# Expert kernel on one core: end stage with VectorE adding the expert rows and ScalarE summing squares, and a drain with six PSUM banks for folds

**Trace summary.** One profiled execution on the slowest core, in us unless ns is written; L12 is line 12 of the kernel. 1 busy time (PEld: TensorE's weight loads), 2 busy tenths in 40 slices (PEclk: granted clock), 3 DMA queues, 4 the chain that ended last, 5 costly groups with the idle time before them and its releaser, 6 DMA issues. The chain is left out here.

```text
span 856.7 us, 16114 instructions
## 1 busy us (share of the span) xinstructions
PE 681.1 (80%) x4656; PEld 494.1 (58%) x4682; DVE 607.7 (71%) x1658; ACT 440.4 (51%) x804; POOL 260.6 (30%) x310
## 2 busy tenths in 40 slices
PE   5998489898999999999878877999978999992000
PEld 4784347474655656474647655877766877771000
DVE  5836978798889888897977653666664666662884
ACT  2224374748455564738463425656664656652133
POOL 2001011307153442516063320323321323322662
PEclk9899799999999999999989887999997999997555
DMA  4503315254535363538255322322393222203922
GB/s 124 188 0 106 70 57 101 70 123 150 124 112 112 118 131 105 122 120 215 83 150 188 112 73 78 98 71 72 100 381 125 92 81 74 82 34 109 309 74 98
DMA packets 81779, 99.16 MB, mean 116 GB/s; under 512 B 7728, under 2 KB 71867, under 8 KB 81596
## 3 DMA queue, kind: packets, MB, share of 16 engines
q1 hardware_dynamic: 65308, 68.81, 24.8%
q0 software_dynamic: 16416, 29.67, 14.6%
HBM read 62.42 MB, written 33.68 MB: 112 GB/s over the span
## 5 line engine op out<-in xcount | busy, mean ns | idle before, releaser
L1648 POOL DMA_INDIRECT scratch_ys<-ye,place x78 | 77.8, 997 | 206.4 <-DVE place L1758 134.5
L52 PE MATMUL down<-words,h_s_e 128*128 x936 | 110.8, 274 | 9.4 <-DVE yb L1768 9.2
L52 PE MATMUL bank<-words 128*128 128x512 bf16 (+1 forms) x566 | 107.7, 344 | 9.2 <-DVE words L946 7.5
L52 PE MATMUL up<-xe_s,words 128*128 128x256 bf16 x936 | 112.2, 278 | 3.0 <-DVE xe_s L1784 1.3
L52 PEld LDWEIGHTS down<-words,h_s_e 128*128 128x128 bf16 x936 | 88.5, 97 | 30.2 <-issue 17.7
L52 PEld LDWEIGHTS up<-xe_s,words 128*128 x936 | 90.3, 99 | 21.8 <-issue 9.7
L52 PE MATMUL bank<-mlp_w,shared 128*128 128x256 bf16 x768 | 88.1, 276 | 2.4 <-DVE shared L921 2.4
L460 POOL DMA_INDIRECT scratch_zs<-rows,pos x64 | 74.3, 1161 | 48.5 <-DVE pos L1033 29.7
L52 PE MATMUL bank<-xn_s,mlp_w 128*128 128x512 bf16 x369 | 83.8, 381 | 5.6 <-DVE xn_s L720 4.6
L52 PEld LDWEIGHTS bank<-words 128*128 128x128 bf16 x576 | 55.4, 98 | 56.1 <-DVE words L946 9.1
L52 PEld LDWEIGHTS bank<-mlp_w,shared 128*128 128x128 bf16 x768 | 75.8, 99 | 13.9 <-DVE shared L921 2.9
(11 more groups left out here) (238 smaller groups left out, 1240.6 us busy)
## 6 DMA issues: line engine op xcount, KB each, us to landing
xr<-scratch_zs SPq DMA_DIRECT2D x39, 264.0 KB
words<-scratch_ys SPq DMA_DIRECT2D x16, 514.0 KB, 8.8
scratch_abel<-staged SPq DMA_DIRECT2D x8, 514.0 KB, 3.6
abel_all<-scratch_abel SPq DMA_DIRECT2D x8, 514.0 KB
x_in<-in_x SPq DMA_DIRECT2D x8, 512.0 KB, 5.0
words<-in_out_b_row SPq DMA_DIRECT2D x8, 512.0 KB, 3.4
x_res<-in_mlp_b_row SPq DMA_DIRECT2D x8, 512.0 KB, 3.6
words<-in_x POOLq DMA_DIRECT2D x8, 512.0 KB, 7.6
```

The costliest lines, as they stand in the source:

```text
L52: last = nc.tensor.matmul(dst, lhs(a, k), rhs(b, k), start=start and n == 0, stop=stop and n == total - 1)
L1648: nc.gpsimd.indirect_dma_start(out=ys_dram[:, :], out_offset=bass.IndirectOffsetOnAxis(ap=place[:, k, s:s + 1], axis=0), in_=ye[:, k % 2, ...
```

**Old kernel.**

- median of 3 runs: 858.12 us (856.52 to 861.2)
- profiled execution's own time: 858.49 us
- its span: 856.7 us
- PE busy: 681.1 us (80%)
- DVE busy: 607.7 us (71%)
- ACT busy: 440.4 us (51%)
- POOL busy: 260.6 us (30%)
- mean granted TensorE clock: 0.914

**Computes.**

```python
xn = (x - mu) * rsqrt(var + EPS) * ln_gamma + ln_beta
abel_out = gelu(xn @ abel_w + abel_b)
logits = xn @ moe_gate_w + moe_gate_b
topw, topi = top_k(logits, 2); topw = softmax(topw)
h = gelu(xn @ ew1[e] + eb1[e])
moe_out = sum over the two chosen e of w[e] * (h @ ew2[e] + eb2[e])
for i in range(3):
    moe_out = moe_out @ expm(gens[i])          # folded into ew2 ahead of the experts
gate = sigmoid(concatenate([abel_out, moe_out]) @ gc_w + gc_b)
mixed = abel_out * (1 - gate) + moe_out * gate
out = layernorm(x + x + mixed)                 # eps 1e-5, no weight or bias
```

**Patch.** In the end stage VectorE adds the two expert rows of every batch itself, the sum of each mixed row comes out of the mixing instruction, ScalarE sums the squares of the row less its mean, and VectorE turns them into variances; normalising a batch comes after the squares of the next. In the drain the folds from `m = 16` on use six banks in turn, with waits that go back six products instead of four; dot products and sums of the last batch are done per 128 tokens between the copies of the logits; the last norm is split ahead of `norm3_rows`, two chunks of `mlp_up` come ahead of `turn4`, and tails of weights, GELU tails, heads and the last exponential stand in another order. The declarations of buffers and semaphores are left out below.

```diff
-        FOLD = (0, 1, 5, 4)
+        def fold_bank(m):
+
+            return bank[(0, 1, 5, 4)[m % 4] if m < 4 * FC else (6, 7, 0, 1, 5, 4)[(m - 4 * FC) % 6]]
 
...
                     act.wait_ge(fold_done, m + 1)
-                    nc.scalar.activation(w2_s[:, 0, m * DG:(m + 1) * DG], bank[FOLD[m % 4]][:, 0:DG], ACT.Copy)\
+                    nc.scalar.activation(w2_s[:, 0, m * DG:(m + 1) * DG], fold_bank(m)[:, 0:DG], ACT.Copy)\
                         .then_inc(w2_head, 1)
...
             z4_heads(LAST - 1)
-            gelus(LAST, range(2, HC - 1))
+            gelus(LAST, range(2, HC))
             branch_gelus(LAST - 1)
-            gelus(LAST, (HC - 1,))
             gap_exps(LAST - 1)
...
             branch_gelus(LAST)
-            w2_heads((3,))
             nc.scalar.preload_act_table_set("natural_log_exp_and_others")
             gap_exps(LAST)
-            w2_heads(range(4, NE))
+            w2_heads(range(3, NE))
 
...
                     dve.wait_ge(w2_head, m + 1)
-                    nc.vector.tensor_tensor(w2_s[:, 1, at], bank[FOLD[m % 4]][:, 0:DG], w2_s[:, 0, at], ALU.subtract)\
+                    nc.vector.tensor_tensor(w2_s[:, 1, at], fold_bank(m)[:, 0:DG], w2_s[:, 0, at], ALU.subtract)\
                         .then_inc(w2_tail, 1)
...
 
-            def logit_rows(j):
+            def logit_rows(j, beside=lambda n: None):
                 for n in range(TT):
...
                     nc.vector.tensor_copy(logits[:, n], branch_bank(j, n)[:, D:TW]).then_inc(lg_r, 1)
+                    beside(n)
                 dve.wait_ge(lg_r, 2 * TT * j + TT)
...
 
-            def dots(j):
+            def dots(j, ns=range(TT)):
                 wait(dve, part_r, TT * j)
-                for n in range(TT):
+                for n in ns:
                     dve.wait_ge(gelu_r, TT * j + n + 1)
...
 
-            def sums(j):
+            def sums(j, ns=range(TT)):
 
                 wait(dve, abx_stored, 16 * j)
-                for n in range(TT):
+                for n in ns:
                     nc.vector.scalar_tensor_tensor(abx[:, n], v[:, n], rs3[:, 0, n:n + 1], abel[j % 2][:, n, 0:D],
...
 
-            w1_tails((1,))
+            def picked_of(j):
+                tops(j)
+                top_indices(j)
+                top_floats(j)
+                one_hots(j)
+                picks(j)
+
+            def dot_and_sum(n):
+                dots(LAST, (n,))
+                sums(LAST, (n,))
+
+            norm2_split(LAST)
             norm3_rows(LAST - 1)
-            norm2_split(LAST)
-            w1_tails(range(2, 6))
-            routed(LAST - 1, LAST)
+            w1_tails((1, 2))
+            gelu_tail(LAST, 0)
+            gelu_tail(LAST, 1)
+            w1_tails((3,))
+            gelu_tail(LAST, 2)
+            gelu_tail(LAST, 3)
+            z4_tails(LAST - 1)
+            w1_tails((4,))
+            gelu_tail(LAST, 4)
+            gelu_tail(LAST, 5)
+            w1_tails((5,))
+            gelu_tail(LAST, 6)
+            gelu_tail(LAST, 7)
+            logit_rows(LAST - 1)
+            picked_of(LAST - 1)
+            dots(LAST - 1)
             sums(LAST - 1)
...
             w2_tails((2,))
-            logit_rows(LAST)
-            tops(LAST)
-            top_indices(LAST)
-            top_floats(LAST)
-            one_hots(LAST)
-            picks(LAST)
+            logit_rows(LAST, dot_and_sum)
+            picked_of(LAST)
             count_on(LAST)
...
             places(LAST)
-            w2_tails((3,))
-            dots(LAST)
-            sums(LAST)
-            w2_tails((4,))
+            w2_tails((3, 4))
 
...
             link(nc.vector.tensor_scalar(tef[:, :], tef[:, :], float(NE - 1), None, ALU.min))
+            w2_tails((5,))
             link(nc.vector.tensor_copy(tile_expert[:, :], tef[:, :]),
...
 
-            w2_tails(range(5, NE))
+            w2_tails(range(6, NE))
 
...
                         pe.wait_ge(pos_r, LAST)
-                    wait(pe, w2_tail, m - 3)
+                    if m < 4 * FC:
+                        wait(pe, w2_tail, m - 3)
+                    elif m >= 4 * FC + 2:
+                        pe.wait_ge(w2_tail, m - 5)
                     for k in range(KC):
-                        last = nc.tensor.matmul(bank[FOLD[m % 4]][:, 0:DG], w2t[:, k * FE + c * P:k * FE + (c + 1) * P],
+                        last = nc.tensor.matmul(fold_bank(m)[:, 0:DG], w2t[:, k * FE + c * P:k * FE + (c + 1) * P],
                                                 turnmat[:, k], start=k == 0, stop=k == KC - 1)
...
             turn2(LAST)
+            mlp_up(LAST, range(0, 2))
             turn4(LAST - 1, BATCHES)
-            mlp_up(LAST, range(0, HC - 1))
+            mlp_up(LAST, range(2, HC))
             branch(LAST - 1, BATCHES)
-            mlp_up(LAST, (HC - 1,))
             mlp_down(LAST, (0,))
...
             def rstd(b):
-                pool.wait_ge(mv_r, TT * b + TT)
+                pool.wait_ge(ve_r, b + 1)
                 wait(pool, res_r, TT * (b - 1))
-                nc.gpsimd.tensor_tensor(rs[:, b % 2], mv[:, b % 2, :, 1], eps_t[:, :], ALU.add).then_inc(ve_r, 1)
-                pool.wait_ge(ve_r, b + 1)
-                nc.gpsimd.tensor_tensor(rs[:, b % 2], rs[:, b % 2], neg_half[:, 0:TT], ALU.pow).then_inc(rs_r, 1)
-
-            def add_both(b):
-                pool.wait_ge(got_in[b], 32)
-                wait(pool, diff_r, b - 1)
-                pool.wait_ge(both_r, b)
-                nc.gpsimd.tensor_tensor(both[:, b % 2], got[:, b, 0], got[:, b, 1], ALU.add)\
-                    .then_inc(both_r, 1)
+                nc.gpsimd.tensor_tensor(rs[:, b % 2], ve[:, b % 2], neg_half[:, 0:TT], ALU.pow).then_inc(rs_r, 1)
 
             over_tiles(pool, send)
-            add_both(1)
             for b in range(BATCHES):
-                if b + 2 < BATCHES:
-                    add_both(b + 2)
                 rstd(b)
...
 
+            def spreads(b):
+                act.wait_ge(mean_r, b + 1)
+                wait(act, ve_r, b - 1)
+                wait(act, spread_r, TT * b)
+                for n in range(TT):
+                    nc.scalar.activation(square[:, n], mix[:, b % MIX, n], ACT.Square,
+                                         bias=less_mean[:, b % 2, n:n + 1], accum_out=spread[:, b % 2, n:n + 1])\
+                        .then_inc(spread_r, 1)
+
             def finished(b):
...
                     gates_of(b + 1)
-                finished(b)
+                spreads(b)
+                if b > 0:
+                    finished(b - 1)
+            finished(BATCHES - 1)
 
...
             def differ(b):
-                if b == 0:
-                    dve.wait_ge(got_in[0], 32)
-                    nc.vector.tensor_tensor(both[:, 0], got[:, 0, 0], got[:, 0, 1], ALU.add).then_inc(both_r, 1)
-                dve.wait_ge(both_r, b + 1)
+                dve.wait_ge(got_in[b], 32)
                 wait(dve, mix_r, TT * (b - 1))
                 wait(dve, gate_r, b - 1)
-                nc.vector.tensor_tensor(diff[:, b % 2], both[:, b % 2], abel[:, b], ALU.subtract).then_inc(diff_r, 1)
+                nc.vector.tensor_tensor(diff[:, b % 2], got[:, b, 0], got[:, b, 1], ALU.add).then_inc(both_r, 1)
+                dve.wait_ge(both_r, b + 1)
+                nc.vector.tensor_tensor(diff[:, b % 2], diff[:, b % 2], abel[:, b], ALU.subtract).then_inc(diff_r, 1)
 
...
                     nc.vector.scalar_tensor_tensor(mix[:, b % MIX, n], diff[:, b % 2, n, 0:D], gate[:, b, n:n + 1],
-                                                   abx[:, b, n], ALU.mult, ALU.add).then_inc(mix_r, 1)
-                for n in range(TT):
-                    dve.wait_ge(mix_r, TT * b + n + 1)
-                    nc.vector.bn_stats(st[:, par, n], mix[:, b % MIX, n]).then_inc(st_r, 1)
+                                                   abx[:, b, n], ALU.mult, ALU.add,
+                                                   accum_out=total[:, par, n:n + 1]).then_inc(mix_r, 1)
                 wait(dve, shift_r, b - 1)
-                for n in range(TT):
-                    dve.wait_ge(st_r, TT * b + n + 1)
-                    nc.vector.bn_aggr(mv[:, par, n], st[:, par, n]).then_inc(mv_r, 1)
+                wait(dve, spread_r, TT * (b - 1))
+                dve.wait_ge(mix_r, TT * b + TT)
+                nc.vector.tensor_scalar(less_mean[:, par], total[:, par], -1.0 / D, None, ALU.mult).then_inc(mean_r, 1)
+
+            def variances(b):
+                dve.wait_ge(spread_r, TT * b + TT)
+                wait(dve, rs_r, b - 1)
+                nc.vector.tensor_scalar(ve[:, b % 2], spread[:, b % 2], 1.0 / D, EPS, ALU.mult, ALU.add).then_inc(ve_r, 1)
 
             def shifts(b):
-                par = b % 2
                 dve.wait_ge(rs_r, b + 1)
-                nc.vector.scalar_tensor_tensor(shift[:, par], mv[:, par, :, 0], -1.0, rs[:, par], ALU.mult, ALU.mult)\
-                    .then_inc(shift_r, 1)
+                wait(dve, res_r, TT * (b - 1))
```

(16 more changed lines are left out.)

**Outcome.** Faster: a run takes 4.2% less time than it did.

The kernel takes 822.64 us (median of 4 runs, 822.21 to 823.88) against 859.29 us before: ratio 0.9578, 95% interval 0.9547 to 0.961, or 36.7 us less. The profiled execution's span fell by 36.3 us, from 856.7 to 820.4.

The account below looks back on a forecast made before the run. The prediction took two stretches, end stage and drain, to be bound by chains of waits, not one engine's total work. It summed 858.1 - 9 (end stage) - 8 (folds) - 3 (earlier up products) = 838 us, range 829 to 848.

Parts of the forecast that it names:

- Mixes without contention: End stage, VectorE: four mixes fall from 3.75 to 1.67 us without GpSimd's additions, taking away 2.1 us of contention.
- 5.4 us a batch in the end stage: End stage: batches follow at 5.4 us instead of 7.73, ScalarE carrying some 5.1 us; net gain about 9 us.
- Folds, 8 us: Drain: two more banks and reordered VectorE and ScalarE work let folds run nearly unbroken, gaining about 8 us.
- Start of the drain, 3 us: Drain: splitting the last norm first starts TensorE's up products at about 431 instead of 435.24; 3 us kept.
- The rival, activation tables in turn: ScalarE: two table loads a batch, 20 us in all, late weights eating the drain's gain: about 863 us; slower 0.02.
- the end stage's 9 us: Net gain forecast for the end stage, from batches at 5.4 us instead of 7.73.
- the drain's 11: Drain gains forecast together: 8 us from nearly unbroken folds and 3 us from earlier up products.

**Why the prediction was right in direction and too small in size.**

The forecast was faster, 838 us with a range of 829 to 848; the kernel takes 822.6, below the range: 20 us were forecast and 36.7 came. The main cause of the outcome is what was forecast, in two halves of equal weight, and each was larger than forecast; what failed is the size of three terms. End stage, 18.4 us less from the first addition to the end: GpSimd's additions no longer hold VectorE up (with this alone changed in the kernel before, VectorE adding the rows, the stage goes from 66.84 to 56.07 us), and the statistics have left VectorE (the rest, to 48.42 us). Drain, 18.0 us less: TensorE no longer stops between folds and no longer runs behind each stop at half its clock.

- **Mixes without contention.** It was argued that the four instructions that mix a batch fall from 3.75 to 1.67 us once GpSimd does not add. Right: they take 1.7 us after (0.48 each, one starting every 0.41), and 1.67 with only the additions moved. With the additions put back on GpSimd in the kernel after, one batch further ahead, a 128x4 VectorE instruction took 2.31 us instead of 0.16 beside an addition of 2.34, and the end stage 60.24 us. The Trainium skill, "SBUF — State Buffer", section "SBUF: two separate sides", says that GpSimd and a VectorE instruction with two SBUF inputs share one port pair as an exclusive lock, which whoever starts first keeps for the whole instruction. The traces agree both ways: 2.31 us for 0.16, and 1.99 us for GpSimd's power of 1.02.
- **5.4 us a batch in the end stage.** This term was mis-sized and is the largest part of the miss. A batch takes 4.57 us at most (from the first to the last mixes 30.1 us, against 37.8 forecast). The sum let gates wait behind normalisations and variances behind squares, and took squares at up to 2.9 us. In the trace four squares take 2.0 us, since the accumulator read of 0.19 us overlaps the next square, and VectorE waits for nothing in the steady turns: it is bound by its own add 1.23, difference 1.23 and mixes 1.7, and ScalarE has the previous batch's squares done in time. Of such a turn of 4.57 us VectorE is busy for 4.40 and ScalarE for 4.23, where the forecast had given ScalarE 5.1. That is 7.7 us of the 9.4 us by which the end stage was underestimated; the last mixes to the end, forecast at 14.5 us, took 12.9, which is 1.6 more.
- **Folds, 8 us.** Mis-sized, 12.1 measured. Four PSUM banks held back the products that fold the second weights, and two of these folds waited 3.59 and 4.44 us for VectorE. The forecast quoted that they also stretch, to 6.75 and 6.25 us from 3.64, but its 8 us are the two waits alone. The stretch adds 5.7 us, which makes 13.75; the kernel after has a new wait of 1.03 us for the last batch's picks and 0.22 us for tails. The size of the stretch differs between executions: with the drain as before and only the additions moved, the waits were 3.58 and 4.25 us and the folds took 5.15 and 5.39 us, by which the 12.1 would be 9.4. That the stretch goes with the waits, stretches of the kernel before show (columns: the stretch, its us, then busy us and instructions of PE, PEld, DVE, ACT, POOL, granted clock, DMA share, GB/s).

```profile
484.50:488.20 3.70, 0.11 (x2) 0.07 (x1) 1.72 (x9) 1.75 (x3) 0.00 (x0) 0.91 0.00 0
488.20:491.50 3.30, 3.30 (x8) 2.65 (x9) 3.30 (x15) 0.39 (x1) 2.40 (x3) 0.50 0.16 56
```

  TensorE stands nearly idle for 3.7 us, and the next eight products run at 0.50 (1.2 GHz). In the kernel after, the folds from there on run at 1.00 (2.4 GHz). The Trainium skill, "TensorE: Matmul & The Clock Gate", section "What's actually happening", has the array fall to half its clock when idle and regain it through activity; the trace agrees in its two levels. With four banks alone put back in the kernel after, the way from the first fold to the last tail took 6.3 us more, with only the old order of tails and copies 6.9 us more: both parts were needed.
- **Start of the drain, 3 us.** Mis-sized low, 5.9 measured, and for another reason than given. The forecast kept 3 of 4.2 us by which the up products (the MLP's first product) start earlier, a discount without a worked reason. They did start 4.6 us earlier, but the first twelve ran at a granted clock of 0.50, and with the old early order alone put back in the kernel after, some 1.8 of 6.0 us come from there: 0.5 us at the start of the branch, and a chunk of up products of 1.3 us that is already done. The other 4.1 us is a term that the sum did not have: in the old order TensorE waits 2.40 us for the GELU of the last up chunk, and the 48 products behind take 7.08 us instead of 5.40. Both stood in the trace of the kernel before. So 3 us of 5.9 looks half right, but the mechanism that it named gave less than that.
- **The rival, activation tables in turn.** It was feared that squares and sigmoid reload ScalarE's tables twice a batch, 20 us in all, for 863 us. It did not happen: the kernel after has one table load of 1.28 us for the end stage, ahead of the first gate, as before. The 863 was no sum of its terms either: with the end stage's 9 us kept, the drain's 11 lost and 20 us of loads it would be 869.

**What to carry to other kernels.**

When a wait on TensorE is removed, count what runs behind it too, and what idle time lies just ahead: a wait of 1.53 us, close behind one of 1.03 that was there anyway, cost 4.5 us, because the fold behind it took 6.65 us instead of 3.72. A start that comes 4.6 us earlier is not yet a gain of 4.6: follow it to the next wait, and see what is left of it there. Additions given to an idle GpSimd are not free where VectorE works on two SBUF operands: 2.35 us there cost VectorE 2.1, and an addition of 1.23 us on VectorE itself was cheaper, all the more as it filled a wait of 1.19 us; look for one instruction in a group that is five times the median. For a loop over engines, lay out the order of each engine over one turn and take the longest, instead of adding the latencies of a chain that the order has already put one batch behind.

**What the runs showed of the hardware that was not expected.**

- The turns between GpSimd and VectorE hold for the smallest instruction too: 128x4 on VectorE took 2.31 us, started 0.05 us behind a GpSimd addition of 2.34 us. And GpSimd's power on 128x4 took 1.94 to 1.99 us beside VectorE's addition or difference of 1.23, against 1.01 to 1.02 alone.
- A short wait may or may not cost the clock. With four banks the granted clock was 0.50 behind a wait of 1.53 us, and TensorE had been busy for only 0.49 of the 3.15 us ahead of the fold, that wait included. With the old late order it stayed 1.00 behind a wait of 1.65 us that followed 3.95 us without a gap. The length of the last wait alone does not tell.
- How much a fold slows down behind the same wait differs between executions: 6.75 us behind 3.59 in one and 5.15 us behind 3.58 in another, with the same drain code.
- An accumulator output costs ScalarE nothing that shows here: squares with one follow at 0.49 us, normalisations without one at about 0.5 (four in 2.07 us). On VectorE four mixes went from 1.67 to 1.7 us.
